# Raw weights loaded without reused slots into the space of the experts' activations, and splits spread over three engines during the first projection

### What is the reference?

```python
# 1. keep the 87 best tokens of each image by a score
xn = (x - mu) * rsqrt(var + 1e-5) * gamma + beta
scores = einsum('bnd,d->bn', xn, w) + b[0]
_, idx = top_k(scores, int(N * 0.7))
h = take_along_axis(x, idx[..., None], axis=1)
# 2. attention, 12 heads of 64, over the kept tokens
q, k, v = split(layernorm(h) @ w_qkv, 3)            # w_qkv: 192 x 2304
h = h + (softmax(q @ k.T * 64 ** -0.5) @ v) @ w_out + b_out
# 3. one shared expert, and the best 2 of 3 routed ones
y = layernorm(h)
probs = sigmoid(y @ router_w + routing_bias)
scores, indices = top_k(probs, 2)                    # divided by their sum
combine_w = (one_hot(indices, 3) * scores[..., None]).sum(-2)
h = h + expert_shared(y) + sum_e combine_w[e] * expert_e(y)
# expert: silu(y @ gate) * (y @ up) @ down, gate and up 192 x 384, down 384 x 192
```

### What was edited?

- `raw`, a tensor that takes the same space as `h_hi` and `h_lo` (its allocation ends before theirs begins), holds the raw expert weights; the third w_qkv piece and later the last expert's down weights go into `th`. No load waits for a slot, except that last one, which waits for the third piece's split.
- The queue of SyncE issues expert 0 right after the w_qkv pieces. When group 0's gather has landed it issues the images of group 1, then experts 1 to 3, `w_out`, and the moves of `v`. Before, the images of group 1 were issued once the first scores were done.
- ScalarE copies the pieces of expert 0 before the first layernorm's second half, and the other nine among the evictions of the first projection. The low parts are subtracted on VectorE (experts 0 and 2) and on GpSimd (experts 1 and 3) before the first step.
- VectorE makes the statistics of group 0 before it waits for the constants.

```diff
@@ -161,13 +161,14 @@
         psum = sb("psum", [KEEP, 4, HU])
         rsum = sb("rsum", [KEEP, 4, HU])
 
+        with nc.sbuf_tensor("raw", [128, 2 * HC * TOK], F32) as raw:
+            pass
         h_hi = sb("h_hi", [128, HC, TOK], F32R)
         h_lo = sb("h_lo", [128, HC, TOK], F32R)
         th_v = sb("th", [128, 4 * I])
         th = th_v[:, 0:4 * TOK].rearrange("p (r n) -> p r n", r=4)
 
-        stage = qk[:, :, :].rearrange("p c n -> p (c n)")[:, 0:4 * PIECE].rearrange("p (r a n) -> p r a n", r=2, a=2)
-        stage_e = th_v[:, :].rearrange("p (r n) -> p r n", r=2)
+        raw_qkv = qk[:, :, :].rearrange("p c n -> p (c n)")[:, 0:4 * PIECE].rearrange("p (r a n) -> p r a n", r=2, a=2)
         spare = qk[:, :, :].rearrange("p c n -> p (c n)")[:, 4 * PIECE:4 * PIECE + (2 + E) * D]
         wrow, brow = spare[:, 0:D], spare[:, D:2 * D]
         rows_r = spare[0:TT, 2 * D:(2 + E) * D]
...
@@ -222,13 +223,25 @@
         TERMS = [(w_lo, 0), (w_hi, 3), (w_rest, 2), (w_rest, 1), (w_hi, 0)]
         CS = NE * NT
 
-        def stage_of_rows(m):
-
-            return stage_e[:, m % 2, :].rearrange("p (a n) -> p a n", a=2)
-
-        def stage_of_down(m):
-
-            return stage_e[:, m % 2, 0:IC * D].rearrange("p (c d) -> p c d", c=IC)
+        def raw_piece(k):
+
+            return raw_qkv[:, k, :, :] if k < 2 else th_v[:, :].rearrange("p (a n) -> p a n", a=2)
+
+        RAW = 4 * I + IC * D
+
+        def raw_rows(m):
+
+            e, k = EP[m]
+            return raw[:, e * RAW + 2 * I * k:e * RAW + 2 * I * (k + 1)].rearrange("p (a n) -> p a n", a=2)
+
+        def raw_down(m):
+
+            e = EP[m][0]
+            src = raw[:, e * RAW + 4 * I:(e + 1) * RAW] if e < NE - 1 else th_v[:, 0:IC * D]
+            return src.rearrange("p (c d) -> p c d", c=IC)
+
+        def qkv_columns(k):
+            return slice(PIECE * PIECES[k], PIECE * (PIECES[k] + 1))
 
         def columns(m):
 
@@ -251,26 +264,25 @@
 
             def load_piece(k):
 
-                if k >= 2:
-                    sp.wait_ge(S["w_los"], k - 1)
-                w = w_qkv[:, PIECE * PIECES[k]:PIECE * (PIECES[k] + 1)]
-                sp.dma_start(stage[:, k % 2, 0, :], w[0:D1, :]).then_inc(S[f"ld_w{k % 2}"], 16)
-                sp.dma_start(stage[0:D2, k % 2, 1, :], w[D1:D, :]).then_inc(S[f"ld_w{k % 2}"], 16)
-                sp.dma_start(stage[D2:2 * D2, k % 2, 1, :], w[D1:D, :]).then_inc(S[f"ld_w{k % 2}"], 16)
-
-            def load_experts_piece(m):
-                if m >= 2:
-                    sp.wait_ge(S["e_los"], m - 1)
-                e, k = EP[m]
-                if k == 2:
-                    w = sh_down if e == 0 else rt_down[e - 1]
-                    sp.dma_start(stage_of_down(m), w.rearrange("(c p) d -> p c d", p=128)).then_inc(S[f"ld_e{m % 2}"], 16)
-                else:
-                    w = (sh_gate, sh_up)[k] if e == 0 else (rt_gate, rt_up)[k][e - 1]
-                    st = stage_of_rows(m)
-                    sp.dma_start(st[:, 0, :], w[0:D1, :]).then_inc(S[f"ld_e{m % 2}"], 16)
-                    sp.dma_start(st[0:D2, 1, :], w[D1:D, :]).then_inc(S[f"ld_e{m % 2}"], 16)
-                    sp.dma_start(st[D2:2 * D2, 1, :], w[D1:D, :]).then_inc(S[f"ld_e{m % 2}"], 16)
+                w = w_qkv[:, qkv_columns(k)]
+                sp.dma_start(raw_piece(k)[:, 0, :], w[0:D1, :]).then_inc(S[f"ld_w{k}"], 16)
+                sp.dma_start(raw_piece(k)[0:D2, 1, :], w[D1:D, :]).then_inc(S[f"ld_w{k}"], 16)
+                sp.dma_start(raw_piece(k)[D2:2 * D2, 1, :], w[D1:D, :]).then_inc(S[f"ld_w{k}"], 16)
+
+            def load_expert(e):
+
+                for m in range(3 * e, 3 * e + 3):
+                    k = EP[m][1]
+                    if k == 2:
+                        w = sh_down if e == 0 else rt_down[e - 1]
+                        if e == NE - 1:
+                            sp.wait_ge(S["w_los"], NPQ)
+                        sp.dma_start(raw_down(m), w.rearrange("(c p) d -> p c d", p=128)).then_inc(S[f"ld_e{e}"], 16)
+                    else:
+                        w = (sh_gate, sh_up)[k] if e == 0 else (rt_gate, rt_up)[k][e - 1]
+                        sp.dma_start(raw_rows(m)[:, 0, :], w[0:D1, :]).then_inc(S[f"ld_e{e}"], 16)
+                        sp.dma_start(raw_rows(m)[0:D2, 1, :], w[D1:D, :]).then_inc(S[f"ld_e{e}"], 16)
+                        sp.dma_start(raw_rows(m)[D2:2 * D2, 1, :], w[D1:D, :]).then_inc(S[f"ld_e{e}"], 16)
 
@@ -305,16 +317,15 @@
             bcast(bias_r[:, :], routing_bias, "ld_bias")
             sp.dma_start(rows_r,
                          router_w.rearrange("d e -> (d e)").partition_broadcast(TT)).then_inc(S["ld_bias"], 16)
-            for k in range(2, NPQ):
-                load_piece(k)
+            load_piece(2)
+            load_expert(0)
+
+            sp.wait_ge(S["ld_h"], 16 * NT)
+            load_x(Group(None, 1))
+            for e in range(1, NE):
+                load_expert(e)
             sp.dma_start(w_o[:, :, :], w_out.rearrange("(c p) d -> p c d", p=128)).then_inc(S["ld_small"], 16)
-            sp.wait_ge(S["f_dot"], GB)
-            load_x(Group(None, 1))
-            load_experts_piece(0)
-            load_experts_piece(1)
             align_v(Group(None))
-            for m in range(2, len(EP)):
-                load_experts_piece(m)
 
             def step(g, ffn, nxt, nxt2):
                 if nxt2:
@@ -457,7 +468,8 @@
                     wait(pe, S["yev_d"], g, 2, 2)
                     if g.reg is None and g.off == 0:
                         pe.wait_ge(S["e_his"], len(EP))
-                        pe.wait_ge(S["e_los"], len(EP))
+                        pe.wait_ge(S["e_los_d"], 3 * (NE // 2))
+                        pe.wait_ge(S["e_los_p"], 3 * (NE // 2))
                 if c == 0 and not projected:
                     wait(pe, S["comb"], g, CS, 0)
                 if c >= 2:
@@ -563,20 +575,19 @@
 
             def split_weights(k):
 
-                act.wait_ge(S[f"ld_w{k % 2}"], 16 * 3 * (k // 2 + 1))
-                cols = slice(PIECE * PIECES[k], PIECE * (PIECES[k] + 1))
-                af(w_hi[:, cols], stage[:, k % 2, 0, :], ACT.Copy)
-                af(w_rest[:, cols], stage[:, k % 2, 1, :], ACT.Copy).then_inc(S["w_his"], 1)
+                act.wait_ge(S[f"ld_w{k}"], 16 * 3)
+                af(w_hi[:, qkv_columns(k)], raw_piece(k)[:, 0, :], ACT.Copy)
+                af(w_rest[:, qkv_columns(k)], raw_piece(k)[:, 1, :], ACT.Copy).then_inc(S["w_his"], 1)
 
             def split_experts(m):
 
-                act.wait_ge(S[f"ld_e{m % 2}"], 16 * sum(1 if EP[i][1] == 2 else 3 for i in range(m % 2, m + 1, 2)))
                 e, k = EP[m]
+                act.wait_ge(S[f"ld_e{e}"], 16 * 7)
                 if k == 2:
-                    af(w_down[:, e, :, 0:D], stage_of_down(m), ACT.Copy).then_inc(S["e_his"], 1)
+                    af(w_down[:, e, :, 0:D], raw_down(m), ACT.Copy).then_inc(S["e_his"], 1)
                 else:
-                    af(w_hi[:, columns(m)], stage_of_rows(m)[:, 0, :], ACT.Copy)
-                    af(w_rest[:, columns(m)], stage_of_rows(m)[:, 1, :], ACT.Copy).then_inc(S["e_his"], 1)
+                    af(w_hi[:, columns(m)], raw_rows(m)[:, 0, :], ACT.Copy)
+                    af(w_rest[:, columns(m)], raw_rows(m)[:, 1, :], ACT.Copy).then_inc(S["e_his"], 1)
 
             def rest_twice(g, k):
 
@@ -661,9 +672,6 @@
                         high_hidden(g + -1, 2 * k - 1)
                     if ffn and k < PH:
                         high_hidden(g + -1, 2 * k)
-                    if not ffn and k < PH:
-                        split_experts(2 * k)
-                        split_experts(2 * k + 1)
                 if nxt:
                     features(xT, 0, 1, S["xt_pe"], g + 1, S["xev_a"])
                     features(xT, 1, 2, S["xt_pe"], g + 1, S["xev_a"])
@@ -690,12 +698,16 @@
             centre(first)
             for k in range(NPQ):
                 split_weights(k)
+            for m in range(3):
+                split_experts(m)
             rest_twice(first, "x")
             centre(first + 1)
             features(xT, 0, 1, S["xt_pe"], first, S["xev_a"])
             features(xT, 1, 2, S["xt_pe"], first, S["xev_a"])
-            for n in ACT_OUT:
+            for i, n in enumerate(ACT_OUT):
                 projected(first, n)
+                if 3 <= i < len(EP):
+                    split_experts(i)
             step(first, False, True, True)
             step(first + 1, True, True, True)
             with act.Fori(2, NG - 2) as i:
@@ -712,10 +724,23 @@
             def split_low(k):
 
                 dve.wait_ge(S["w_his"], k + 1)
-                cols = slice(PIECE * PIECES[k], PIECE * (PIECES[k] + 1))
-                v.tensor_tensor(w_lo[:, cols], stage[:, k % 2, 0, :], w_hi[:, cols].bitcast(F32), ALU.subtract)
-                v.tensor_tensor(w_rest[D2:2 * D2, cols], stage[D2:2 * D2, k % 2, 1, :],
+                cols = qkv_columns(k)
```

(59 more changed lines are left out.)

### Where does the old version spend its time?

How to read it: one execution, slowest core, us unless ns; L and a number is a source line. 1 busy time by engine, 2 the same in 40 slices (tenths; PEclk the granted TensorE clock), 3 DMA queues, 4 the chain that set the end, 5 groups by cost and what they waited for, 6 DMA issues and landing times.

```text
span 2249.1 us, 59543 instructions
## 1 busy us (share of the span) xinstructions
PE 2173.3 (97%) x18560; PEld 2074.5 (92%) x18560; DVE 1669.8 (74%) x5326; ACT 1318.8 (59%) x5147; POOL 791.8 (35%) x1189
## 2 busy tenths in 40 slices
PE   3699999999999999999999999999999999999997
PEld 2599999999999999999999999999999999999997
DVE  4477777777777777777777777777777877777765
ACT  2675556665556665556665556665556665556662
POOL 2433334333333333334333333333334333333323
PEclk9599999999999999999999999999999999999998
DMA  4211110011110011110011110011110011110000
GB/s 116 76 32 37 36 31 22 19 35 35 35 31 23 17 35 35 35 31 21 19 35 35 35 32 22 19 34 35 35 31 21 20 35 35 35 31 22 17 21 10
DMA packets 60803, 72.25 MB, mean 32 GB/s; under 512 B 14820, under 2 KB 46820, under 8 KB 60760
## 3 DMA queue, kind: packets, MB, share of 16 engines
q1 hardware_dynamic: 51544, 63.02, 10.3%
q0 software_dynamic: 9216, 8.69, 1.6%
HBM read 28.78 MB, written 8.55 MB: 17 GB/s over the span
## 4 chain that ended last, share of the span: by engine, by line
PE 94%; DMA 2%; issue 1%; POOL 1%; ACT 1%; DVE 1%; SPq 0%; POOLq 0%; DVEq 0%; ACTq 0%
PE ps L473 27%; PE ps L491 15%; PE ps L402 14%; PE ps L504 8%; PE ps L405 8%; PE ps L425 6%; PE ps L433 6%; PE ps L450 6%; PE ps L365 2%; DMA h<-in_x_dram,idx 1%; PE ps L347 1%; PE ps L357 0%; DMA th<-n_L_ffn_routed_gate_dram 0%; POOL h L1086 0%; ACT p L612 0%
## 5 line engine op out<-in xcount | busy, mean ns | idle before, releaser
L1146 POOL TENSOR_TENSOR h_lo<-th,h_hi 128x348 fp32r<-128x348 f32 x384 | 357.0, 947 | 463.7 <-ACT h_hi L631 462.8
L473 PE MATMUL ps<-yT,w_hi 128*128 128x348 f32 x1536 | 496.5, 324 | 0.0
L612 ACT ACTIVATE p<-ps,nmx 87x87 f32<-87x87 f32 x1536 | 487.0, 335 | 9.6 <-DVE nmx L828 9.6
L473 PE MATMUL ps<-yT,w_rest 128*128 128x348 f32 x1536 | 370.5, 323 | 0.0
L491 PE MATMUL ps<-w_down,h_hi 128*116 128x384 f32 x1152 | 331.3, 343 | 0.0
L612 ACT ACTIVATION_READ_ACCUMULATOR p<-ps,nmx 87x1 f32 x1536 | 319.8, 208 | 0.0
L1086 POOL DMA_INDIRECT h<-in_x_dram,idx x96 | 126.3, 1316 | 478.4 <-issue 430.0
L473 PEld LDWEIGHTS ps<-yT,w_hi 128*128 128x128 f32 x1536 | 292.9, 191 | 0.0
L473 PE MATMUL ps<-yT,w_lo 128*128 128x348 f32 x768 | 277.8, 362 | 5.9 <-DVE th L850 4.0
L473 PEld LDWEIGHTS ps<-yT,w_rest 128*128 128x128 f32 x1536 | 270.0, 189 | 0.0
L491 PE MATMUL ps<-w_down,h_lo 128*116 128x256 f32 x1152 | 261.0, 281 | 0.0
(11 more groups left out here) (118 smaller groups left out, 4559.0 us busy)
## 6 DMA issues: line engine op xcount, KB each, us to landing
v<-vt SPq DMA_DIRECT2D x64, 240.0 KB
xt<-in_x_dram SPq DMA_DIRECT2D x32, 336.0 KB
v<-vt SPq DMA_DIRECT2D x64, 144.0 KB
out_dram<-acc SPq DMA_DIRECT2D x32, 252.0 KB
v<-vt SPq DMA_DIRECT2D x64, 48.0 KB
v<-vt SPq DMA_DIRECT2D x64, 39.0 KB
v<-vt SPq DMA_DIRECT2D x64, 30.0 KB
h<-in_x_dram,idx POOLq DMA_INDIRECT x96, 4.0
```

The costliest lines, as they stand in the source:

```text
L473: last = mm(dst, w[:, c0:c0 + 128], yT[:, xk, :], start=(k == 0), stop=(k == 4))
L612: af(p[:, u % 2, b, :], ps[0:KEEP, u % 2, b * KEEP:(b + 1) * KEEP], ACT.Exp, scale=-1.0, bias=nmx[:, u // 2 % 2, u % 2, b:b + 1], accum_ou ...
L1146: q.tensor_tensor(h_lo[:, c, :], th[:, c % 4, :], h_hi[:, c, :].bitcast(F32), ALU.subtract).then_inc(S["h_los"], 1)
```

### How long did it take before?

| | |
|---|---|
| time, median of 3 runs | 2249.6 us (2247.67 to 2249.67) |
| profiled execution, its own time | 2250.85 us |
| its span in the profile | 2249.1 us |
| TensorE busy | 2173.3 us (97%) |
| VectorE, ScalarE, GpSimd busy | 74%, 59%, 35% |
| chain that ended last, by engine | TensorE 94%, DMA 2%, the others 1% each |
| an eviction of the projection on ScalarE (`vt`, line 604) | 492 ns |

### What happened to the run time?

Run time stayed within half a per cent, down by 0.38%.

| | before | after |
|---|---|---|
| median of 6 runs | 2248.58 us (2247.67 to 2249.67) | 2239.74 us (2239.39 to 2242.03) |
| span of the profiled execution | 2249.1 us | 2237.6 us |

The ratio is 0.9962 with a 95% interval of 0.9949 to 0.9975: 8.8 us less, where 18.5 us were forecast. The time lies just inside the stated range of 2224 to 2240 us; the gain is less than half of the forecast one.

A forecast was written before the change was run, and what follows sets the result against it. TensorE was taken as busy without a break from about 110 us, so savings at the start count one for one: 7 + 12.5 - 1 = 18.5 us; 2249.6 - 18.5 = 2231 us, range 2224 to 2240.

The forecast's parts named there:

- the two places of gain: Before about 110 us: the head, about 7 us less, and the first step, some 12.5 us less.
- Added ... may delay the second gather and the first row maximum by 1 us: Before the first step: GpSimd's last split and VectorE's three may delay the second gather and first row maximum by 1 us.
- about 7 us less: Head: gather wait about 5 us less, statistics some 2 us, against 0.5 to 1 us for the second images.
- The shorter wait for the gather: Head: third piece and expert 0 should land before the first gather starts, which returns about 5 us of its 9.24.
- The images that now load behind the gather: Head: the second images load only behind the gather, a cost put at 0.5 to 1 us.
- the 2 us of the earlier statistics: Head: 1.15 us of statistics leave the chain behind the constants, worth some 2 us with the aggregation.
- 45.6 to 33 us: First step, exponentials to last weighing: without splits between its activations 45.6 us becomes 33, some 12.5 us less.
- six passes of 5.2 us: First step: each pass costs scores about 1 us, row maximum 0.88, exponentials 2.48, copy and hand-overs some 0.8.
- a tail of 3: First step: a tail of 3 us added to the six passes, to make 33 us.
- Nine splits of ScalarE among the evictions of the projection: First projection, 42 to 60 us: nine splits, about 7 us, among fourteen evictions of 0.49 us, should fit.
- what was won before 110 us was kept to the end: From about 110 us TensorE is busy without a break; a microsecond taken from the start should come off one for one.

### Why was the prediction wrong?

The direction and the two places of gain were right. The size was not: 18.5 us forecast, 8.8 measured (2248.58 to 2239.74 us). At the start of the second projection, from where both kernels do the same work, it was 9.0 us. Of the 9.5 us that are missing there, 4.9 are in the stretch from the start of the first projection to the first exponential, 2.2 in the head before it, 1.6 in the step, from the first exponential to the last weighing, and 0.8 in the output projection.

**The main cause of the gain.** The first step had a chain of waits: a load of raw weights waited for its slot, the slot for GpSimd's subtraction, that subtraction for the gather of the next group, and ScalarE, in order, held the attention behind it. The chain of the kernel before shows it behind the gather's landing at 69.08 us:

```profile
69.15 1.00 POOL w_lo L1136
...
72.53 1.00 POOL w_rest L1139
73.54 0.34 SPq L271
...
74.49 2.39 DMA th<-n_L_ffn_routed_gate_dram
...
77.33 0.51 ACT w_rest L579
77.84 0.34 ACT pT L619
```

Without these waits the time from the first exponential to the end of the last weighing fell from 47.0 to 36.1 us, and the first projection started 4.8 us earlier, with a first gather whose last wait was 3.96 us in place of 9.24. With the new loads and every split back in its old place in the step, the step fell to 40.0 us, the projection started 3.9 us earlier than before, and the kernel took 2240.12 us, as much as with the whole change. So the new loads explain the gain; spreading the splits over three engines added nothing on balance. That kernel also kept the new order of the loads and the earlier statistics, so how much each of these gives in the head is not separated.

**The failed step: "Added ... may delay the second gather and the first row maximum by 1 us".** The work put ahead of the first step was priced at 1 us. It cost 5.9 us: from the start of the first projection to the first exponential it was 18.9 us before and 24.8 after. Two things that the forecast did not sum stand in VectorE's queue ahead of the row maximum, 6.3 us together. (0.4 us of them were free: before the change the row maximum was done at 60.50 us and the exponential waited for a copy on ScalarE until 60.93.) Its own three splits, 3.0 us by their rows (58.10 to 61.08), were counted as if they had a pause to lie in. And its rank and mask operations took 4.7 us in place of 1.4, because GpSimd's subtractions ran beside them. With GpSimd's subtractions moved behind its gather, the stretch was 21.6 us; with only VectorE's splits moved away, 22.4; with both, 18.5 us, and the kernel took 2235.72 us. Counted from the end of the projection's first 30 products, whose own time scatters, it is 11.5 us before, 17.4 with the change, 14.0 and 14.4 with one of the moves, and 11.5 with both. The forecast priced operations by their time alone and not by what ran beside them.

**The head: "about 7 us less".** It was 4.8. The shorter wait for the gather was priced well (9.24 to 3.96 us, 5.3 against 5 forecast): before the change the DMA engines were busy throughout it, at 219 GB/s, and after it they were about a third busy from 24 to 28 us. No run puts those loads back alone, but in all seven kernels without them beside the gather that wait was 3.96 to 4.80 us. In the kernel before, the next images too went out only at 24.19 us, behind the third piece's wait for a slot. The images that now load behind the gather cost next to nothing, as VectorE was busy until they had landed. But the 2 us of the earlier statistics did not arrive: the kept numbers were there at 17.03 us in place of 19.72, and the gather still started at 21.2, because GpSimd first waits for the bias and router rows, which landed at 20.1. The forecast followed VectorE's chain and not the second condition of the gather. With that wait put behind the gather, it started at 18.35 and the projection 1.4 us earlier. Its first issue took 2.30 us in place of 1.52 there, which is 0.8 of the 1.5 us that were lost again; it began while a subtraction of VectorE ran.

**The step: 45.6 to 33 us.** It went from 45.6 to 34.7 us (47.0 to 36.1 with the last weighing itself), a gain of 10.9 against 12.5, and this is partly luck. The forecast's own terms, six passes of 5.2 us and a tail of 3, make 34 us and not 33. The mis-sized term is the pass: 5.2 us forecast, 5.8 measured. Against that the tail of 3 us was not there: from the exponentials of the sixth pass to the last weighing it was 6.0 us (90.64 to 96.67), a pass and little more. These errors nearly cancel. The path of the pass was another one too. The sum had scores of about 1 us, a row maximum, all the exponentials and no weighing; the chain of the kernel after has half of the exponentials, a copy, the weighing, the scores and the transpositions, and no row maximum, TensorE's part one behind the other and at half speed (start us, us, what):

```profile
79.04 1.16 ACT p L623 x7
...
80.27 0.47 ACT pT L630
...
80.79 1.43 PE ps L461 x16
82.22 1.41 PE ps L436 x16
83.63 0.83 PE ps L444 x4
```

The same sixteen products take 0.76 and 0.78 us, and the four transpositions 0.47, once the clock is up (132.41, 133.17 and 133.96 us of the same chain):

```profile
132.41 0.76 PE ps L461 x16
133.17 0.78 PE ps L436 x16
133.96 0.47 PE ps L444 x4
```

The granted clock is 0.50 from 60 to 100 us, TensorE's lower level of 1.2 GHz, and the stages of the kernel before already said so (0.59 from 60 to 80 us, 0.50 from 80 to 100). The slow stretch also reached further into the output projection, 7.66 us in place of 6.86. An attempt to hold the clock with unused products held it only until 66 us, so how much shorter a pass would be at full clock is not shown.

**What held.** Nine splits of ScalarE among the evictions of the projection cost nothing: in the kernel with GpSimd's subtractions and VectorE's three splits both moved, and these nine in place, that stretch was 18.5 us, no longer than the 18.9 of before. The loads came early enough for them. And what was won before 110 us was kept to the end: 9.0 us at the second projection, 8.8 us in the medians.

### What carries over to other kernels?

When work is moved out of a stage, write down the whole queue of the engine that receives it, up to the next instruction that others wait for, and sum it; a free engine by its busy share may have its pause on the wrong side of that instruction. Price VectorE's small operations anew wherever GpSimd starts to read memory beside them: 0.15 us became 0.8. And when a chain is shortened, look for every other condition of its end, as the gather here had a second one, met at 20.1 us where the first was met at 17.2.

### What did the hardware show that was not expected?

- An operation of VectorE on 125x4 elements with two inputs in SBUF waits out a subtraction of GpSimd, 0.82 us in place of 0.15; four mask operations with one input in SBUF (int16 to fp16) took 2.75 us in place of 0.79 beside GpSimd; but an operation of 0.17 us on 125x4 float32 elements between them was not touched. (The last began 0.03 us before a GpSimd subtraction did, so it alone says little.)
- An issue of a gather on GpSimd seems to wait for a two-input subtraction of VectorE that is running when it begins: four first issues that began inside one took 1.81 to 2.30 us and ended 1.39 to 1.41 us after it, four others took 1.52. One of these, in the kernel before, began 0.04 us after a subtraction did, and that subtraction took 1.03 us in place of 0.95. No run was made to test this.
- The granted clock in the profile does not tell all: in the first 4.5 us of the first projection of the kernel after it reads 1.00, while the products start 0.32 us apart; from there on the same products start 0.17 us apart. With both moves the slow stretch lasts 3.3 us and the first 30 products 7.07, with only VectorE's splits moved 5.6 and 8.00.
- GpSimd's indirect gathers are issued 0.30 us apart, but in the 12th and the 23rd group one issue comes 3.5 to 3.8 us after the one before it, with nothing that the profile shows as its cause. The next layernorm's statistics then wait, and a group that otherwise takes 67.1 us takes 69.4 to 72.6 over the traces of all kernels here. The row of GpSimd's timeline after:

```profile
734.87 1.28 POOL L1115 DMA_INDIRECT h<-in_x_dram,idx  x1 [3.68 <-issue]
```
